# A graph network on eight cores: inputs 2 and 3 loaded ahead of the weights, the first weight part split in two, 12 warm-up products for 24, and a new order of all queues

**Profile.** How to read it: one execution, slowest core, us unless ns; L and a number is a source line. 1 busy time by engine, 2 the same in 40 slices (tenths; PEclk the granted TensorE clock), 3 DMA queues, 4 the chain that set the end, 5 groups by cost and what they waited for, 6 DMA issues and landing times.

```text
span 205.4 us, 5159 instructions; the slowest of 8 cores (204.1 to 205.4 us)
## 1 busy us (share of the span) xinstructions
PE 185.0 (90%) x1784; PEld 142.7 (69%) x1784; DVE 163.7 (80%) x549; ACT 119.7 (58%) x362; POOL 86.6 (42%) x116
## 2 busy tenths in 40 slices
PE   5999999999999897989999999998999579689780
PEld 5998776887788585866787777865768457466540
DVE  0242989768739999979998996989999989889564
ACT  3453639495176124228998878941543299899620
POOL 3461041114247357560303590567548403555812
PEclk9999999999999999999999999999999999999997
DMA  5999960852100500210000000000110200000022
GB/s 155 217 290 271 274 234 19 205 174 78 26 27 2 118 13 2 71 45 3 3 0 3 3 0 3 0 3 0 44 38 0 77 5 3 2 3 0 0 79 77
DMA packets 6936, 13.17 MB, mean 64 GB/s; under 512 B 896, under 2 KB 5120, under 8 KB 6912
## 3 DMA queue, kind: packets, MB, share of 16 engines
...
## 4 chain that ended last, share of the span: by engine, by line
PE 49%; DVE 33%; POOL 8%; issue 7%; ACT 2%; POOLq 0%; DVEq 0%; ACTq 0%
PE psum L430 33%; PE psum L578 4%; DVE scores_or_probsT L856 4%; DVE minus_min L866 4%; PE psum L497 4%; POOL probs L980 3%; DVE x L813 2%; DVE z L839 2%; PE psum L538 2%; DVE sidesT_lo L713 2%; PE psum L549 2%; DVE bn L770 2%; PE psum L438 2%; PE psum L563 2%; POOL root L948 2%
## 5 line engine op out<-in xcount | busy, mean ns | idle before, releaser
L430 PE MATMUL psum<-actT_hi,w_sides_hi 128*128 128x256 f16 x144 | 39.3, 273 | 0.3 <-DVE actT_lo L830 0.3
L430 PE MATMUL psum<-actT_hi,w_sides_lo 128*128 128x256 f16 x144 | 39.2, 273 | 0.0
L430 PE MATMUL psum<-actT_lo,w_sides_hi 128*128 128x256 f16 x144 | 39.2, 273 | 0.0
L666 ACT ACTIVATE probs<-scores_or_probsT,minus_max 128x128 f32<-128x128 f32 x96 | 37.1, 392 | 0.3 <-DVE minus_max L856 0.3
L980 POOL TENSOR_TENSOR probs<-probs,prob_scale 128x512 f32<-128x512 f32 x24 | 25.4, 1082 | 22.6 <-DVE prob_scale L888 22.6
L948 POOL TENSOR_TENSOR root<-moments,half_power 128x1 f32<-128x1 f32 x16 | 11.1, 695 | 53.7 <-DVE moments L777 53.6
L598 ACT ACTIVATE sidesT_hi<-psum 128x512 f16<-128x512 f32 x24 | 14.2, 593 | 21.5 <-PE psum L430 21.3
L856 DVE CUSTOM_DVE_ANT_0 scores_or_probsT<-psum,edge_bias 128x128 f32<-128x128 f32 x96 | 21.5, 284 | 3.1 <-PE psum L538 3.1
L598 ACT ACTIVATE scores_or_probsT<-psum 128x512 f32<-128x512 f32 x24 | 13.2, 591 | 13.5 <-PE psum L549 13.4
L713 DVE TENSOR_TENSOR sidesT_lo<-psum,sidesT_hi 128x512 f16<-128x512 f32 x24 | 16.3, 680 | 5.4 <-ACT sidesT_hi L598 5.3
L430 PE MATMUL psum<-x1T_hi,w_sides_hi 128*128 128x256 f16 x72 | 19.6, 273 | 0.1
...
## 6 DMA issues: line engine op xcount, KB each, us to landing
...
```

The lines of the kernel that those rows point to most:

```text
L430: last = pe.matmul(to, lhs(lh, t), rhs(rh, t), start=(t == 0 and k == 0), stop=(t == HC - 1 and k == 2))
L666: last = act.activation(probs[s][:, h, :], scores_or_probsT[s][:, h, :], ACT.Exp, bias=minus_max[s][:, h:h + 1], scale=-1.0, accum_out=row ...
```

**Starting point.**

| what | value |
| --- | --- |
| two timed runs | 207.39 and 225.46 us |
| profiled execution: time, span | 207.23 us, 205.4 us |
| spans of the 8 cores | 204.1 to 205.4 us |
| busy: TensorE, VectorE, ScalarE, GpSimd | 90%, 80%, 58%, 42% of the span |
| chain that ended last | TensorE 49%, VectorE 33%, GpSimd 8% |

**Task.**

```python
x = _layernorm(x + gnn(x, adj))            # x (64, 128, 384), adj (64, 128, 128), float32
x = _layernorm(x + attention(x, adj))

# gnn, two layers:
m_left, m_right = h @ W_left[l].T, h @ W_right[l].T
u = (h @ m_left.T) / temper * (adj_tri + diag_mask) + (h @ m_right.T) / temper * adj_tri.T
e = exp(u) * adj
attention = e / (e.sum(axis=2, keepdims=True) + 1e-10)
h = relu(_layer_norm(attention @ (h @ W_lin[l].T + b_lin[l]), ln_a[l], ln_b[l]))

# attention, 12 heads of 32:
q, k, v = x @ Wq.T, x @ Wk.T, x @ Wv.T + bv
a = softmax(q @ k.T * SCALE + adj)         # rows that are all zero give zero
return (a @ v) @ Wo.T + bo
```

**Modification.** Graphs 3 and 2 are loaded first, and TensorE begins with the pair 2 and 3 in place of 0 and 1. The first weight part is split at the middle (left side, right side) into two parts with a DMA, a high and a low step each; all later parts are renumbered, and a product waits for each side's half just before it. The low halves of inputs 0 and 1 are made by VectorE (`first_x_lo`) and not by GpSimd; those of 2 to 7 stay. There are 12 warm-up products for 24. The whole timetable is replaced; its beginning and its last lines are shown.

```diff
-WARM_UP = 24
+WARM_UP = 12
-SIDES = [[0, 1, 2], [4, 5, 6], [8, 9, 10]]
-FULL = [3, 7, 11, 12]
+SIDES = [[(0, 1), (2,), (3,)], [(5,), (6,), (7,)], [(9,), (10,), (11,)]]
+FULL = [4, 8, 12, 13]
-PARTS = 13
+PARTS = 14
 TIMETABLE = """
-0:load_w0 1:load_xT 0:load_xT 0:load_w1 3:load_xT 2:load_xT 0:w_hi0 1:x_hi 0:x_hi 0:load_w2 1:x_lo 0:w_hi1 0:w_lo0
-0:x_lo 3:x_hi 0:load_lin0_rows 0:m0_0 0:load_adj 0:w_lo1 2:x_hi 0:w_hi2 3:x_lo 1:load_adj 0:m0_1 0:w_lo2 2:x_lo
+3:load_xT 2:load_xT 0:load_w0 1:load_xT 2:x_hi 0:load_w1 3:x_hi 0:load_xT 0:w_hi0 2:x_lo 0:w_lo0 3:x_lo 0:w_hi1
+0:load_w2 0:x_hi 1:x_hi 0:load_w3 0:w_hi2 1:load_adj 0:w_lo1 3:load_adj 0:w_hi3 0:load_adj 1:first_x_lo 2:load_adj
+0:first_x_lo 0:w_lo2 2:m0_0 0:load_w5 0:m0_0 2:m0_1 0:m_hi0_0 2:m_hi0_0 2:m_hi0_1 0:w_lo3 0:m0_1 0:m_lo0_0 0:m0_2
...
-6:o_hi 5:root_out 6:o_lo 4:root_out 7:oT 6:y 7:o_hi 7:o_lo 5:result 4:result 6:add 6:bn_out 6:aggr_out 7:y 6:var_out
-4:store 7:add 5:store 7:bn_out 7:aggr_out 7:var_out 6:root_out 7:root_out 6:result 7:result 6:store 7:store
+4:root_out 5:var_out 7:p_copy2 7:oT 7:o_hi 5:root_out 6:o_lo 5:result 7:o_lo 4:result 5:store 4:store 6:y 6:add 6:bn_out
+6:aggr_out 7:y 7:add 6:var_out 6:root_out 7:bn_out 7:aggr_out 7:var_out 7:root_out 6:result 6:store 7:result 7:store
 """
...
-            for c, part in enumerate(parts):
-                place = (k * CHUNKS + c) * SIDE_COLUMNS
-                home, half = divmod(k * CHUNKS + c, 2)
-                part_columns[part] = slice(place, place + SIDE_COLUMNS)
-                stage[part] = homes[home][:, half * SIDE_COLUMNS:(half + 1) * SIDE_COLUMNS]
-                w_part[part] = [w_sides[h][:, k, c, :] for h in (HI, LO)]
+            for c, pieces in enumerate(parts):
+                columns = SIDE_COLUMNS // len(pieces)
+                for i, part in enumerate(pieces):
+                    place = (k * CHUNKS + c) * SIDE_COLUMNS + i * columns
+                    home, within = divmod(place, 2 * SIDE_COLUMNS)
+                    part_columns[part] = slice(place, place + columns)
+                    stage[part] = homes[home][:, within:within + columns]
+                    w_part[part] = [w_sides[h][:, k, c, i * columns:(i + 1) * columns] for h in (HI, LO)]
...
             def both_sides(n, use, k, c, source):
 
-                weight_split(n, SIDES[k][c])
                 bank_free(n, use)
...
                 for side in range(2):
+                    weight_split(n, SIDES[k][c][side * (len(SIDES[k][c]) - 1)])
...
                         pe.wait_ge(x_hi_ready.sem, x_hi_ready.at(g, "x_hi"))
-                        pe.wait_ge(x_lo_ready.sem, x_lo_ready.at(g, "x_lo"))
+                        if g < PAIR:
+                            pe.wait_ge(first_x_lo_ready.sem, first_x_lo_ready.at(g, "first_x_lo"))
+                        else:
+                            pe.wait_ge(x_lo_ready.sem, x_lo_ready.at(g, "x_lo"))
...
+            def first_x_lo(n):
+
+                dve.wait_ge(x_hi_ready.sem, x_hi_ready.at(n, "x_hi"))
+                lo, hi = (actT[h][pair_set(n)][:, :, n % PAIR, :] for h in (LO, HI))
+                dve.tensor_tensor(lo, input_or_hT[n % SETS][:, :, :], hi, ALU.subtract)\
+                   .then_inc(first_x_lo_ready.sem, 1)
```

More of the change, by code:

```diff
@@ L39 @@
 TIMETABLE = """
-0:load_w0 1:load_xT 0:load_xT 0:load_w1 3:load_xT 2:load_xT 0:w_hi0 1:x_hi 0:x_hi 0:load_w2 1:x_lo 0:w_hi1 0:w_lo0
-0:x_lo 3:x_hi 0:load_lin0_rows 0:m0_0 0:load_adj 0:w_lo1 2:x_hi 0:w_hi2 3:x_lo 1:load_adj 0:m0_1 0:w_lo2 2:x_lo
-0:m_hi0_0 2:m0_0 0:load_w3 0:m0_2 0:masks 3:load_adj 0:m_lo0_0 0:m_hi0_1 0:m_lo0_1 0:load_w5 0:m_hi0_2 2:m0_1 1:masks
-0:m_lo0_2 0:edge_bias 0:w_hi3 0:u0 0:w_lo3 0:mask0 1:u0 0:side0 0:lin0 0:load_w7 0:load_rows 2:m_hi0_0 2:m_lo0_0 1:mask0
-1:side0 0:load_w4 3:masks 0:exp0 2:m_hi0_1 0:att0 1:lin0 2:m_lo0_1 0:w_hi5 1:exp0 0:w_hi7 0:lin_bias0 0:ctx0 2:load_adj
@@ L45 @@
[L45 to L94, removed]
@@ L95 @@
-7:direct 7:scores0 6:residual 5:p_scale0 7:scores1 6:probs1 4:oT 5:p_scale1 5:p_scale2 4:o_hi 7:scores2 6:min 5:v
-6:probs2 6:live 5:pT0 6:inverse 5:pT1 4:o_lo 5:pT2 6:prob_scale 6:p_scale0 6:v 5:v_bias 5:p_copy0 7:min 7:v_bias 4:y
-6:p_scale1 6:pT0 7:probs0 4:add 4:bn_out 5:p_copy1 5:p_copy2 7:live 7:probs1 6:p_scale2 7:probs2 5:oT 6:pT1 5:o_hi
-6:p_copy0 6:v_bias 7:inverse 6:p_copy1 7:prob_scale 6:pT2 7:p_scale0 7:p_scale1 7:p_scale2 5:o_lo 5:y 7:pT0 5:add
-7:residual 7:pT1 6:p_copy2 5:bn_out 7:pT2 5:aggr_out 6:oT 5:var_out 7:p_copy0 4:aggr_out 7:p_copy1 4:var_out 7:p_copy2
@@ new lines @@
+1:masks 0:w_hi5 0:m_hi0_1 0:load_w4 2:m0_2 2:m_lo0_0 0:m_lo0_1 0:load_w8 0:m_hi0_2 0:w_hi4 2:m_lo0_1 0:w_lo5 3:masks
+0:masks 0:m_lo0_2 1:u0 0:u0 0:load_w7 1:load_x 0:w_lo4 2:m_hi0_2 0:mask0 1:mask0 2:m_lo0_2 0:side0 1:side0 0:lin0 0:exp0
+1:lin0 0:load_lin0_rows 1:exp0 0:lin_bias0 0:load_rows 0:att0 1:edge_bias 2:masks 0:ctx0 1:att0 1:lin_bias0 1:ctx0 2:u0
+3:load_x 0:bn_ctx0 0:aggr_ctx0 1:bn_ctx0 0:root_ctx0 0:spread0 1:aggr_ctx0 2:mask0 0:load_w9 0:scale0 2:side0
+1:root_ctx0 1:spread0 0:w_hi8 3:u0 1:scale0 0:shift_ctx0 3:mask0 3:lin0 1:shift_ctx0 0:norm0 3:side0 1:norm0 0:w_lo8
@@ new lines @@
+0:load_w11 0:zT 0:load_w10 2:exp0 2:lin0 0:load_w6 3:exp0 2:att0 3:lin_bias0 0:relu 1:zT 3:att0 3:ctx0 0:h_hi
+2:lin_bias0 0:h_lo 1:relu 3:bn_ctx0 1:h_hi 0:w_hi11 3:aggr_ctx0 4:load_xT 0:load_w12 0:load_w13 0:w_hi6 1:h_lo 2:ctx0
+3:root_ctx0 2:bn_ctx0 2:aggr_ctx0 0:lin1 2:edge_bias 0:w_lo6 5:load_xT 3:spread0 0:w_hi7 2:root_ctx0 0:m1_0 2:spread0
+2:scale0 2:shift_ctx0 2:norm0 3:scale0 3:shift_ctx0 3:norm0 0:m1_1 3:zT 0:m_hi1_0 0:load_x 0:w_lo7 0:m_lo1_0 3:relu
+0:m1_2 3:h_hi 2:zT 0:m_hi1_1 3:h_lo 0:m_lo1_1 1:lin1 0:m_hi1_2 0:m_lo1_2 0:u1 2:relu 1:u1 2:h_hi 2:h_lo 0:w_hi13 1:mask1
@@ new lines @@
+0:mask1 5:x_hi 2:m1_0 1:side1 0:edge_bias 1:exp1 0:w_lo11 4:x_hi 0:side1 2:m_hi1_0 0:exp1 0:lin_bias1 2:load_x 0:att1
+2:m1_1 1:att1 2:m_lo1_0 2:m1_2 1:lin_bias1 5:x_lo 2:m_hi1_1 2:m_lo1_1 2:m_hi1_2 0:ctx1 1:ctx1 2:m_lo1_2 3:u1 0:bn_ctx1
+1:bn_ctx1 1:aggr_ctx1 2:u1 3:mask1 0:aggr_ctx1 4:x_lo 3:edge_bias 2:mask1 7:load_xT 0:w_hi9 3:side1 0:root_ctx1
+1:root_ctx1 3:exp1 2:side1 4:load_adj 3:lin1 1:spread1 0:w_lo13 7:x_hi 2:lin1 5:load_adj 1:scale1 4:m0_0 3:att1
+6:load_xT 1:shift_ctx1 0:spread1 1:norm1 3:lin_bias1 2:exp1 2:lin_bias1 3:ctx1 1:gain 0:w_hi12 4:m0_1 4:m0_2 3:bn_ctx1
@@ new lines @@
+1:sum 2:att1 0:scale1 4:m_hi0_0 0:shift_ctx1 4:m_lo0_0 2:ctx1 4:lin0 1:bn_sum 0:norm1 5:masks 6:load_adj 1:aggr_sum
+4:m_hi0_1 0:w_lo9 3:aggr_ctx1 4:m_hi0_2 1:var_sum 0:w_hi10 4:masks 0:gain 4:m_lo0_1 4:m_lo0_2 5:u0 0:w_lo10 3:root_ctx1
+2:bn_ctx1 3:spread1 7:load_adj 0:sum 4:lin_bias0 4:u0 1:root_sum 4:mask0 7:x_lo 0:bn_sum 6:x_hi 5:lin0 4:side0
+2:aggr_ctx1 5:mask0 0:aggr_sum 3:scale1 5:side0 3:shift_ctx1 1:x1 4:exp0 6:x_lo 0:var_sum 2:root_ctx1 4:att0 2:spread1
+6:m0_0 0:root_sum 3:norm1 2:scale1 1:xT 0:x1 3:gain 5:exp0 4:ctx0 4:bn_ctx0 0:xT 6:m0_1 2:shift_ctx1 4:aggr_ctx0 3:sum
@@ new lines @@
+6:m_hi0_0 5:att0 0:xT_hi 3:bn_sum 1:xT_hi 5:lin_bias0 2:norm1 0:xT_lo 3:aggr_sum 1:xT_lo 4:root_ctx0 6:lin0 5:ctx0
+5:bn_ctx0 2:gain 4:spread0 3:var_sum 3:root_sum 4:scale0 6:m0_2 4:shift_ctx0 0:w_lo12 6:m_lo0_0 6:m_hi0_1 5:aggr_ctx0
+4:norm0 6:m_hi0_2 0:qk0 6:masks 4:zT 5:root_ctx0 5:spread0 5:scale0 0:qk_hi0 3:x1 7:masks 0:qk1 6:m_lo0_1 0:qk_hi1
+4:relu 5:shift_ctx0 5:norm0 6:m_lo0_2 0:qk2 6:u0 5:zT 7:u0 2:sum 0:qk_lo0 6:lin_bias0 0:qk_lo1 2:bn_sum 0:qk_hi2
+0:qk_lo2 4:h_hi 1:direct 6:mask0 7:mask0 7:lin0 2:aggr_sum 5:relu 4:h_lo 5:h_hi 6:load_x 5:h_lo 4:m1_0 4:m_hi1_0
@@ new lines @@
+2:var_sum 1:scores0 1:probs0 1:scores1 3:xT 1:scores2 7:side0 3:xT_hi 7:load_x 0:direct 7:lin_bias0 2:root_sum 4:m1_1
+6:side0 0:scores0 6:exp0 2:x1 4:m_lo1_0 7:exp0 5:lin1 2:xT 1:probs1 7:att0 6:att0 3:xT_lo 4:m1_2 4:m_hi1_1 2:xT_hi
+0:scores1 0:scores2 7:ctx0 1:probs2 2:xT_lo 4:m_lo1_1 0:residual 4:edge_bias 4:m_hi1_2 6:ctx0 0:probs0 0:probs1
+1:residual 7:bn_ctx0 6:bn_ctx0 1:inverse 1:min 5:lin_bias1 6:aggr_ctx0 1:live 6:root_ctx0 4:m_lo1_2 2:qk0 1:prob_scale
+6:spread0 7:aggr_ctx0 0:probs2 2:qk_hi0 2:qk_lo0 7:root_ctx0 0:inverse 6:scale0 7:spread0 1:v 5:u1 6:shift_ctx0
@@ new lines @@
+1:p_scale0 7:scale0 6:norm0 0:min 1:p_scale1 4:u1 4:mask1 0:live 2:qk1 6:zT 2:qk_hi1 7:shift_ctx0 2:qk2 0:v 0:prob_scale
+4:side1 5:mask1 7:norm0 1:pT0 5:side1 1:p_scale2 2:qk_lo1 2:residual 2:qk_hi2 2:qk_lo2 6:relu 5:exp1 1:p_copy0 2:direct
+1:v_bias 0:p_scale0 6:h_hi 0:v_bias 4:exp1 0:pT0 7:zT 5:att1 2:scores0 1:pT1 4:att1 7:relu 3:v 0:p_scale1 6:h_lo 5:ctx1
+0:p_copy0 1:pT2 1:p_copy1 2:scores1 3:v_bias 2:probs0 1:p_copy2 4:lin1 2:scores2 0:p_scale2 5:load_x 0:pT1 5:bn_ctx1
+1:oT 4:lin_bias1 0:p_copy1 5:aggr_ctx1 5:root_ctx1 1:o_hi 7:h_hi 2:min 0:pT2 5:spread1 5:scale1 7:h_lo 0:p_copy2
@@ new lines @@
+5:shift_ctx1 2:probs1 4:ctx1 1:o_lo 3:direct 5:edge_bias 2:live 3:scores0 0:oT 5:norm1 2:probs2 3:scores1 4:load_x 1:y
+3:scores2 4:bn_ctx1 1:add 6:m1_0 2:inverse 4:aggr_ctx1 1:bn_out 0:o_hi 5:gain 2:prob_scale 3:min 4:root_ctx1 3:probs0
```

(26 more changed lines are left out.)

**Effect.** The kernel now needs 3.3% less time.

| | before | changed |
| --- | --- | --- |
| median time | 207.33 us (8 runs, three of them at 224.7 to 226.5) | 200.28 us (9 runs, 200.02 to 201.04) |
| ratio | 1 | 0.9668, 95% interval 0.9653 to 0.9684 |
| spans of the cores, profiled execution | 204.1 to 205.4 us | 197.0 to 197.9 us |

The change gains 7 us, 3.3%.

The account below looks back on a forecast made before the run. TensorE was taken as the bound from its first product at 10.50 us. Starting 3.2 us earlier less 0.8 us gave 2.4 us, the drain zero; from 207.4 us the forecast was 204.8 us, range 200.8 to 208.2.

Parts of the forecast that it names:

- pricing the new order at nothing: Middle and drain: TensorE-bound middle keeps the opening's gain; the new queue order counts only in the drain, at zero.
- The drain, where the doubt was put: 150 to 180 us, TensorE busy 24.45 of 30: new queue order decides, priced zero, error 2 to 3 us either way.
- the opening, at 2.4 us: Start of the kernel: first products about 3.2 us earlier, less about 0.8 us for slow first products, net 2.4 us.
- The 6.1: Opening: 24 warm-up passes, at 6 to 7 passes per us, were to end near 6.1 us.
- 0.8 us given back to a slow TensorE: Opening: with less warm-up, first products run at the slow pace for 1 to 2 us, costing about 0.8 us.
- The direction: Whole kernel: faster, 207.4 to 204.8 us; chances 0.27 faster by over 2%, 0.65 within 2%, 0.08 slower by over 2%.
- the warm-up as what bounds the start of the kernel before: Opening before the change: 24 warm-up products end last and set TensorE's start at 10.50 us, not data.

**Why the prediction was wrong.**

**The main cause.** The kernel fell from 207.33 to 200.28 us because of the new order of the steps between 60 and 140 us. With the new order kept up to 140 us and the old one behind it the ratio to the kernel before was 0.9737; with the new order up to 60 us alone it was 0.9964. So those steps are worth 2.3% of 3.3%, 4.7 us. Two things lie in the gain. One is VectorE instructions stretched beside wide GpSimd instructions: with 40 of GpSimd's wide instructions left out and one-column ones of about the same latency in their places, the old order gained 1.8% (203.66 against 207.40 us), the new one only 0.5% (0.9621 against 0.9668), and the distance between them went from 7.05 to 3.78 us. By the interval of the ratios that difference lies between 1.5 and 4 us; about 1 us of it arose ahead of 50 us of TensorE's work, where no collision was saved, so the collisions are 2 to 3 us. The other is not isolated, but its size is: between 50 and 140 us of TensorE's work the new order's lead grew by 4.8 us on the median core, and with the collisions mostly gone in both orders still by 3.2 us.

**What the collisions are.** In the kernel before, a multiplication of 128x128 with both operands in SBUF took 0.28 us in the median and up to 1.02 where a GpSimd instruction ran beside it, while an instruction with an operand in PSUM kept its 0.54 us in the same stretch. 21 VectorE instructions were lengthened by 11.8 us in all; in the changed kernel 15 by 7.1 us. The new order also hides what is left of it: the 4.9 us of stretching that the edit took from the new order gave 0.5% of the time, the 8.4 us that it took from the old one 1.8%. The Trainium skill's page "SBUF — State Buffer", section "Who interferes with whom", says that a VectorE instruction with two SBUF inputs contends with a GpSimd instruction that reads SBUF, the later one waiting for the whole of the other, and that one with at most one SBUF input outside the two-port modes does not. The trace agrees, with those numbers.

**The step that failed: pricing the new order at nothing.** The forecast took the middle as bound by TensorE, since it was busy 48.48 of 50 us from 100 us on, and let the new order count only in the drain, at 0 with an error of 2 to 3 us. The busy share was no measure. It did not look at 60 to 100 us, where TensorE was busy 37.06 of 40 us and VectorE 37.26, and it could not show the small pauses between products: counted by work, the kernel before took 98.2 us for the products from 50 to 140 us of work, the changed one 93.0 us. That is 5.2 us in the stretch priced at nothing. The drain, where the doubt was put, gave about 0.7%, and that figure compares runs on two chips.

**The step that was over-priced: the opening, at 2.4 us.** The first product was to come 3.2 us earlier, with the 12 warm-up products over at 6.1 us. On the slowest cores it came 2.3 us earlier, at 8.22 for 10.50 us, and the warm-up was over at 7.23 us, on other cores between 6.6 and 7.8. The 6.1 was a misreading: 6 to 7 passes were counted in each microsecond, but a pass that spans the edge of a window is counted in both, and in the kernel before the same 24 passes had lasted until 7.76 us. What ended last on the slowest core was not GpSimd's low halves, ready at 6.75 us, but the half weight part behind the two inputs in the queue, which ScalarE could copy only at 6.96 us. Then TensorE waited another 0.8 us for the second half and the low halves of inputs 0 and 1, and after 10 us of work the lead was 1.2 us. The new opening with the old order behind it made the whole kernel only 0.2% faster (0.9979), 0.4 us. The kernel before with 12 warm-up products for 24 and nothing else was 0.4% faster (0.9956), 0.9 us. So it was right that in the kernel before the warm-up held the start and not the data. The early inputs and the split showed no gain in front of the old order. In front of the new one, with 24 warm-up products in both, cores 4 to 7 had a median span of 200.70 us with them and 202.15 without (cores 0 to 3, at a lower clock, 205.65 and 206.10). So what this part of the opening is worth depends on the order behind it; how the 1.4 us come about is not shown.

**The step that happened on two cores only: 0.8 us given back to a slow TensorE.** The forecast expected the first products to run at the slow pace for 1 to 2 us. On the slowest core they lay 0.11 us apart from the first, 9 in the microsecond from 8.20 us, as the next ones did. On cores 2 and 4, where the warm-up ended last and the first product began at 7.55 us, the first four took 0.8 us where 0.11 us apart they would take 0.4, so 0.4 us was given back there. The profile's granted clock reads 1.00 (2.4 GHz) in all these stretches; the slow pace is seen in the distances, 0.21 us falling to 0.11, and in the warm-up's weight loads, 333 ns early and 192 ns late. The Trainium skill's page "TensorE: Matmul & The Clock Gate", Part 1, has TensorE start at 1.2 GHz and rise to 2.4 GHz after sustained work, with which those distances agree.

**What held.** The direction, and the warm-up as what bounds the start of the kernel before. TensorE is indeed the engine in which the lead is kept: the 1.2 us after 10 us of work were still 1.5 us after 50. The sum of the terms was 205.0 us and the forecast 204.8; the 0.2 us between them has no term.

**What stays open.** With most collisions gone, 3.8 us still lie between the two orders, and the lead by work grows by 3.2 us in the middle. What in the order does that is not isolated. TensorE's waits there point to VectorE's normalised rows: with the collisions mostly gone the old order still waited 1.5 us for them at one place and 0.6 us elsewhere, the new order not at all. The wait for the attention weights (1.1 us before, none changed) was a collision, since it went with them. Moving only the weights' steps to their new places made the old order 3.7% slower, by a wait of 3.3 us for one weight part and a granted clock near 0.55 for 4 us behind it, in the opening, so that run tells nothing of the middle.
